# Softmax chain in place in PSUM, masks made in edge-block steps, and another spread of the type gathers

**Profiler page.** How to read it: one execution, slowest core, us unless ns; L and a number is a source line. 1 busy time by engine, 2 the same in 40 slices (tenths; PEclk the granted TensorE clock), 3 DMA queues, 4 the chain that set the end, 5 groups by cost and what they waited for, 6 DMA issues and landing times.

```text
span 1089.8 us, 26087 instructions
## 1 busy us (share of the span) xinstructions
PE 1029.4 (94%) x7400; PEld 972.2 (89%) x7400; DVE 940.5 (86%) x2645; ACT 844.0 (77%) x2550; POOL 873.6 (80%) x705
## 2 busy tenths in 40 slices
PE   5889999999999999999979799989999999999994
PEld 4779999999999999999868687878999999999993
DVE  5879888898888988889999889758999999999992
ACT  3877777777777777777768788887888888888883
POOL 5588888888888888888788888946888888888884
PEclk9999999999999999999989899998999999999997
DMA  4876666666666666666546456856666666766741
GB/s 157 303 260 223 231 236 231 236 231 231 220 234 227 229 231 231 233 225 219 189 148 219 156 200 238 301 192 180 176 188 192 199 196 199 199 199 200 201 139 43
DMA packets 121390, 227.29 MB, mean 209 GB/s; under 512 B 33587, under 2 KB 61486, under 8 KB 121184
## 3 DMA queue, kind: packets, MB, share of 16 engines
q1 hardware_dynamic: 104000, 189.54, 52.9%
q0 software_dynamic: 17248, 36.08, 10.4%
HBM read 137.84 MB, written 93.59 MB: 212 GB/s over the span
## 4 chain that ended last, share of the span: by engine, by line
PE 82%; DVE 7%; issue 5%; ACT 3%; SPq 2%; DMA 1%; DVEq 0%; POOL 0%; ACTq 0%; POOLq 0%
PE ps L992 8%; PE ps L865 7%; PE ps L844 6%; PE ps L904 5%; PE ps L905 4%; PE ps L906 4%; PE ps L858 4%; PE ps L859 4%; PE ps L860 4%; PE ps L1031 4%; PE ps L1002 2%; PE ps L1004 2%; PE ps L926 2%; PE ps L1003 2%; PE ps L972 2%
## 5 line engine op out<-in xcount | busy, mean ns | idle before, releaser
L688 POOL TENSOR_TENSOR zin<-xin,bff_row 128x1024 f32<-128x1024 f32 x98 | 233.4, 2382 | 31.9 <-DVE stat L1446 13.9
L1474 DVE SCALAR_TENSOR_TENSOR yn<-ps,r,bc 128x256 f32<-128x256 f32 x391 | 169.2, 474 | 60.8 <-PE ps L860 37.4
L865 PE MATMUL ps<-w_mix,zT 128*128 128x256 f32 x780 | 189.1, 393 | 8.0 <-DVE yn L1474 4.5
L865 PEld LDWEIGHTS ps<-w_mix,zT 128*128 128x128 f32 x780 | 147.7, 197 | 31.6 <-ACT zT L1111 8.0
L1126 ACT ACTIVATE junk<-yn 128x256 f32<-128x256 f32 x391 | 157.8, 415 | 9.5 <-DVE yn L1474 9.2
L1446 DVE BATCH_NORM_STATS2 stat<-zin 128x6 f32<-128x256 f32 x391 | 135.4, 408 | 1.9 <-issue 1.6
L730 POOL DMA_INDIRECT ty<-in_node_type_dram,src_i x98 | 103.9, 1061 | 25.7 <-issue 23.7
L742 POOL DMA_INDIRECT xs<-in_x_dram,idx x98 | 93.8, 957 | 29.6 <-issue 29.6
L766 POOL DMA_INDIRECT out_dram<-oe,idx x98 | 97.9, 999 | 24.0 <-issue 20.2
L858 PE MATMUL ps<-mix_hi,z_hi 128*128 128x256 f32 x392 | 114.2, 291 | 3.0 <-DVE z_lo L1511 3.0
L844 PE MATMUL ps<-ident,xin 128*128 128x128 f32 (+1 forms) x782 | 106.8, 282 | 8.9 <-DMA xin<-in_x_dram 8.9
(11 more groups left out here) (220 smaller groups left out, 3589.7 us busy)
## 6 DMA issues: line engine op xcount, KB each, us to landing
xin<-in_x_dram SPq DMA_DIRECT2D x97, 512.0 KB, 4.0
out_dram<-on SPq DMA_DIRECT2D x97, 512.0 KB, 3.1
xd_o<-xdT SPq DMA_DIRECT2D x49, 256.0 KB
v_o<-vT SPq DMA_DIRECT2D x49, 256.0 KB, 2.2
v<-v_o SPq DMA_DIRECT2D x49, 256.0 KB, 2.6
xd<-xd_o SPq DMA_DIRECT2D x49, 256.0 KB
abc<-a_o SPq DMA_DIRECT2D x196, 64.0 KB, 2.6
sbc<-same_o SPq DMA_DIRECT2D x49, 128.0 KB, 3.1
```

The source lines that it names most:

```text
L688: pool.tensor_tensor(z, xx, bb, ALU.add).then_inc(n_z, 1)
L865: last = mm(ps[0:np_, half(g, j), (j % 2) * D:(j % 2 + 1) * D], zT[:, g % 2, k, j * P:j * P + np_], w_mix[:, k, :], start=k == 0, stop=k = ...
L1474: last = dve.scalar_tensor_tensor(out=yn[0:np_, q, j * D:(j + 1) * D], in0=ps[0:np_, half(g, j), (j % 2) * D:(j % 2 + 1) * D], scalar=r1[0 ...
```

**Timings so far.**

- time, median of 3: 1093.58 us (1093.03 to 1094.83)
- profiled execution: time, span: 1091.44 us, 1089.8 us
- busy share of the span: PE 94%, PEld 89%, DVE 86%, ACT 77%, POOL 80%

**Computes.**

```python
def reference(x, src, dst, edge_attr_64, edge_weight, node_type_100, L0_gnn_W_qkv, L0_gnn_b_qkv, L0_gnn_W_ff, L0_gnn_b_ff, L1_gnn_embed_table, L1_gnn_W_dist, L1_gnn_b_dist, L1_gnn_W_comb, L1_gnn_b_comb):
    def _L0_gnn_ref(x, edge_index, W_qkv, b_qkv, W_ff, b_ff):
        N = 50000
        M = 12500
        H = 8
        DK = 32
        DV = 32
        DE = 256
        senders, receivers = (edge_index[0], edge_index[1])
        qkv = x @ W_qkv.T + b_qkv
        Q = qkv[:, :DK * H].reshape(N, H, DK)
        K = qkv[:, DK * H:2 * DK * H].reshape(N, H, DK)
        V = qkv[:, 2 * DK * H:].reshape(N, H, DV)
        att = jnp.einsum('mhd,mhd->mh', Q[receivers], K[senders]) * INV_SQRT_DK
        seg_max = jax.ops.segment_max(att, receivers, num_segments=N)
        e = jnp.exp(att - jax.lax.stop_gradient(seg_max)[receivers])
        denom = jax.ops.segment_sum(e, receivers, num_segments=N)[receivers]
        attention = jnp.where(denom > 0, e / denom, jnp.zeros_like(e))
        out = jax.ops.segment_sum(attention[:, :, None] * V[senders], receivers, num_segments=N)
        return out.reshape(N, H * DV) @ W_ff.T + b_ff
    def _L1_gnn_ref(node_z, node_feats, senders, receivers, edge_weight, edge_feats, embed_table, W_dist, b_dist, W_comb, b_comb):
        N = 50000
        E = 12500
        C = 256
        RBF = 64
        NUM_SPECIES = 100
        CUTOFF = 5.0
        cut = 0.5 * (jnp.cos(edge_weight * jnp.pi / CUTOFF) + 1.0)
        cut = cut * (edge_weight < CUTOFF).astype(jnp.float32)
        W = (edge_feats @ W_dist + b_dist) * cut[:, None]
        x_j = embed_table[node_z][senders]
        msgs = x_j * W
        agg = jax.ops.segment_sum(msgs, receivers, num_segments=node_feats.shape[0])
        out = jnp.concatenate([node_feats, agg], axis=1) @ W_comb + b_comb
        return out
    edge_index = jnp.stack([src, dst])
    x = _layernorm(x + _L0_gnn_ref(x, edge_index, L0_gnn_W_qkv, L0_gnn_b_qkv, L0_gnn_W_ff, L0_gnn_b_ff), axis=-1)
    x = _layernorm(x + _L1_gnn_ref(node_type_100, x, src, dst, edge_weight, edge_attr_64, L1_gnn_embed_table, L1_gnn_W_dist, L1_gnn_b_dist, L1_gnn_W_comb, L1_gnn_b_comb), axis=-1)
    return x
```

**Modification.**

- The masks (`same_c`, `next_c`, `first_c`, `last_c`) are made by VectorE in the steps of edge blocks 22, 26, 30, 34 and 38 and not in steps 58 to 61; they get memory of their own that the edge blocks do not use, and the two `tensor_scalar` masks have an accumulator.
- ScalarE copies the scores from PSUM to `ex_c`; the scans and combinations then work in place in the PSUM banks that hold the scores (`chunks_c`). The exponential is written twice, to PSUM and to `ex_c`.
- The first and last columns of the chunks are copied to `ends_c` for TensorE, and the marks of `links` are read from PSUM directly.
- TensorE's small products of the chain come after the products of their step and not ahead of them.
- Type gathers: blocks 2, 5, 8, ... take a second one (before: every odd block), and 33 remain for the steps from 58 on (before: 25). The types are converted in step 92 (before: 84) and transposed and copied in step 94 (before: 91). `split`, the share of ScalarE in the last scaling of a step, falls from 2 to 1 accordingly later. SyncE's program is not changed.

```diff
--- before.py
+++ after.py
@@ -204,8 +204,11 @@
     def sx(name, shape, dt=F32):
         return softmax.enter_context(nc.sbuf_tensor(name, shape, dt))
 
-    same_c, next_c, first_c, last_c, neg_a, neg_b = (sx(n, [RC, CH]) for n in ("same_c", "next_c", "first_c", "last_c", "neg_a", "neg_b"))
-    run_c, seg_c, ex_c, a_c = (sx(n, [RC, CH]) for n in ("run_c", "seg_c", "ex_c", "a_c"))
+    neg_a, neg_b, run_c, seg_c, ex_c, a_c = (sx(n, [RC, CH]) for n in ("neg_a", "neg_b", "run_c", "seg_c", "ex_c", "a_c"))
+    under_edges = sx("under_edges", [RC, 7 * D])
+    same_c, next_c, first_c, last_c = (sx(n, [RC, CH]) for n in ("same_c", "next_c", "first_c", "last_c"))
+    mask_sum = sx("mask_sum", [RC, 3])
+    ends_c = sx("ends_c", [RC, 2])
     softmax.close()
 
     last_pass = ExitStack()
@@ -233,9 +236,9 @@
     ze_hi, ze_lo = (z_hi[:, :, c, :].rearrange("p a (c n) -> p a c n", c=2) for c in range(DC))
     num_hi, num_lo = (z_lo[:, :, c, :].rearrange("p a (c n) -> p a c n", c=2) for c in range(DC))
     xdT, vT = (sb(n, [P, 2, 2, EB]) for n in ("xdT", "vT"))
-    qr, kr = (sb(n, [P, 2, EB]) for n in ("qr", "kr"))
+    qr = sb("qr", [P, 2, EB])
     prod = sb("prod", [P, 2 * D])
-    rest = sb("rest", [P, 13 * D])
+    rest = sb("rest", [P, 15 * D])
 
 
     s_w = sem("weights_landed")
@@ -341,6 +344,8 @@
              "running_sum", "chunk_sum", "sum_rows", "scan1", "sum_scans", "shift1", "sum_carries", "sum_columns", "sum0", "sum", "reciprocal",
              "attention")
     step = {name: k + 1 for k, name in enumerate(STEPS)}
+    c_sc = sem("scores_copied")
+    c_ends = sem("chunk_end_columns")
     c_edge = sem("chunk_ends_transposed")
     c_colp = sem("carries_in_columns")
     c_ex = sem("exponential_ready")
@@ -424,7 +429,7 @@
 
     def split(g):
 
-        return 3 if not relaxed(g + 1) else 2 if g < AFTER + B // 2 else 1
+        return 3 if not relaxed(g + 1) else 2 if g < AFTER + T - B - B // 3 else 1
 
     def within(b):
 
@@ -447,6 +452,7 @@
         eng.sem_inc(passed, 1)
 
     A, AB, C = 5, slice(5, 7), 7
+    chunks_c = ps[0:RC, AB, :].rearrange("p a n -> p (a n)")[:, 0:CH]
 
 
     @block.sync
@@ -776,10 +782,10 @@
                 senders(b + 2)
             if within(b):
                 type_gather(b)
-                if b % 2 == 1:
-                    type_gather(B + b // 2)
-            if B + B // 2 + g - AFTER in range(B + B // 2, T):
-                type_gather(B + B // 2 + g - AFTER)
+                if b % 3 == 2:
+                    type_gather(B + b // 3)
+            if B + B // 3 + g - AFTER in range(B + B // 3, T):
+                type_gather(B + B // 3 + g - AFTER)
             if inside(g - 2) and relaxed(g - 1):
                 final(g - 2)
             if g == LEAD - 4:
@@ -802,7 +808,7 @@
                 pool.wait_ge(c_mask, 4)
                 pool.wait_ge(c_step, step["chunk_maximum"])
                 pool.tensor_scalar(neg_b[:], last_c[:], FAR, -FAR, ALU.mult, ALU.add).then_inc(c_neg, 1)
-            if g == AFTER + 26:
+            if g == AFTER + 34:
                 pool.wait_ge(n_ty, 16 * T)
                 pool.tensor_copy(tyf[:], ty[:, :, 0]).then_inc(n_tf, 1)
         final(G - 2)
@@ -937,12 +943,13 @@
             last.then_inc(c_att, 1)
 
         def chunk_ends(n):
-            pe.wait_ge(c_step, step[("flags", "flag_rows", "chunk_sum")[n]])
+            pe.wait_ge(c_step, step[("flags", "links", "chunk_sum")[n]])
             if n == 0:
                 pe.wait_ge(e_q, B)
             else:
+                pe.wait_ge(c_ends, n)
                 pe.wait_ge(c_step, step[("", "chunk_maximum", "maximum_columns")[n]])
-            of = [flags[:, k:k + 1] for k in range(3)] if n == 0 else [seg_c[:, CH - 1:CH], seg_c[:, 0:1]]
+            of = [flags[:, k:k + 1] for k in range(3)] if n == 0 else [ends_c[:, 1:2], ends_c[:, 0:1]]
             for k, col in enumerate(of):
                 last = mm(ps[0:1, C, k * P:k * P + RC], col, ident[0:RC, 0:RC], start=True, stop=True)
             last.then_inc(c_edge, 1)
@@ -955,7 +962,7 @@
 
         def type_transposes():
             pe.wait_ge(n_tf, 1)
-            pe.wait_ge(c_step, step["difference"])
+            pe.wait_ge(c_step, step["attention"])
             pe.transpose(ps[0:T, A, 0:P], tyf[:], ident[:]).then_inc(s_tyt, 1)
 
         FF, ZP, MIX, AGG, AT, EMB, WD = (0, 1), 2, 3, 4, 5, 6, 7
@@ -1043,20 +1050,6 @@
         pe.wait_ge(s_wready, 2)
         for g in range(G):
             b = g - LEAD
-            if g == AFTER + 1:
-                score_chunks()
-            if g == AFTER + 4:
-                chunk_ends(0)
-            if g == AFTER + 7:
-                chunk_ends(1)
-            if g == AFTER + 9:
-                carry_columns(0)
-            if g == AFTER + 16:
-                chunk_ends(2)
-            if g == AFTER + 18:
-                carry_columns(1)
-            if g == AFTER + 33:
-                type_transposes()
             if b == 0:
                 pe.wait_ge(s_wtc, 6)
                 pe.wait_ge(s_wlo, 6)
@@ -1075,6 +1068,20 @@
                 k_product(b)
                 v_product(b)
             z_product(g, 1)
+            if g == AFTER + 1:
+                score_chunks()
+            if g == AFTER + 4:
+                chunk_ends(0)
+            if g == AFTER + 7:
+                chunk_ends(1)
+            if g == AFTER + 9:
+                carry_columns(0)
+            if g == AFTER + 16:
+                chunk_ends(2)
+            if g == AFTER + 18:
+                carry_columns(1)
+            if g == AFTER + 36:
+                type_transposes()
 
         pe.wait_ge(c_out, 16)
         pe.wait_ge(c_same, 16 * NCH)
@@ -1275,10 +1282,17 @@
                     act.activation(mix_hi[:, k, :], w_mix[:, k, :], ACT.Copy).then_inc(s_mix, 1)
             if within(b):
                 v_copy(b)
+            if g == AFTER + 2:
+                act.wait_ge(c_att, 1)
+                for par in range(2):
+                    act.wait_ge(e_xdo[par], 16 * len(range(par, B, 2)))
+                    act.wait_ge(e_vo[par], 16 * len(range(par, B, 2)))
+                act.activation(ex_c[:], chunks_c, ACT.Copy).then_inc(c_sc, 1)
             if g == AFTER + 13:
                 act.wait_ge(c_step, step["difference"])
+                act.activation(chunks_c, run_c[:], ACT.Exp, scale=SCALE).then_inc(c_ex, 1)
                 act.activation(ex_c[:], run_c[:], ACT.Exp, scale=SCALE).then_inc(c_ex, 1)
-            if g == AFTER + 33:
+            if g == AFTER + 36:
                 act.wait_ge(s_tyt, 1)
                 act.activation(ty_rows[:], ps[0:T, A, 0:P], ACT.Copy).then_inc(s_tyc, 1)
         squares(G - 1, 0)
@@ -1547,8 +1561,6 @@
             dve.wait_ge(s_tab, 1)
             dve.tensor_tensor(tab2[:, 1, :], tab[:], tab2[:, 0, :], ALU.subtract).then_inc(s_tab, 1)
 
-        scores_c = ps[0:RC, AB, :].rearrange("p a n -> p (a n)")[:, 0:CH]
-
         def in_rows(n, k):
 
             dve.wait_ge(c_edge, n + 1)
@@ -1571,6 +1583,11 @@
             dve.wait_ge(c_colp, n + 1)
             dve.tensor_copy(carry[:, n, :], ps[0:RC, C, 3 * P:3 * P + 2]).then_inc(c_step, 1)
             dve.wait_ge(c_step, step["sum_columns" if n else "maximum_columns"])
+
+        MASKS = {22: -2, 26: 0, 30: 1, 34: 2, 38: 3}
+
+        def chunk_end_columns():
+            dve.tensor_copy(ends_c[:], chunks_c[:, 0:CH:CH - 1]).then_inc(c_ends, 1)
 
         def softmax_step(k):
 
@@ -1583,27 +1600,32 @@
             elif k == 1:
                 dve.tensor_tensor(next_c[:], dcf[:, 1:CH + 1], dcf[:, 2:CH + 2], ALU.is_equal).then_inc(c_mask, 1)
             elif k == 2:
-                dve.tensor_scalar(first_c[:], dcf[:, 1:CH + 1], dcf[:, 1:2], None, ALU.is_equal).then_inc(c_mask, 1)
+                dve.tensor_scalar(first_c[:], dcf[:, 1:CH + 1], dcf[:, 1:2], None, ALU.is_equal, ALU.add, accum_out=mask_sum[:, 0:1]).then_inc(c_mask, 1)
                 dve.wait_ge(c_mask, 3)
                 dve.tensor_copy(flags[:, 0:1], same_c[:, 0:1]).then_inc(c_step, 1)
                 dve.tensor_copy(flags[:, 1:2], first_c[:, CH - 1:CH]).then_inc(c_step, 1)
                 dve.tensor_copy(flags[:, 2:3], next_c[:, CH - 1:CH]).then_inc(c_step, 1)
             elif k == 3:
-                dve.tensor_scalar(last_c[:], dcf[:, 1:CH + 1], dcf[:, CH:CH + 1], None, ALU.is_equal).then_inc(c_mask, 1)
+                dve.tensor_scalar(last_c[:], dcf[:, 1:CH + 1], dcf[:, CH:CH + 1], None, ALU.is_equal, ALU.add, accum_out=mask_sum[:, 1:2]).then_inc(c_mask, 1)
             elif k == 4:
                 dve.wait_ge(c_neg, 1)
-                dve.wait_ge(c_att, 1)
-                dve.tensor_tensor_scan(out=run_c[:], data0=neg_a[:], data1=scores_c, initial=-FAR, op0=ALU.add, op1=ALU.max).then_inc(c_step, 1)
+                dve.wait_ge(c_sc, 1)
+                dve.tensor_tensor_scan(out=chunks_c, data0=neg_a[:], data1=chunks_c, initial=-FAR, op0=ALU.add, op1=ALU.max).then_inc(c_step, 1)
             elif k == 5:
```

(42 more changed lines are left out.)

**Predicted.** GpSimd was taken to bound the node steps at 4.63 us. The sum -23.9 + 9 + 1.4 + 2 (masks) + 3 (late load), about -8.5 us, gave 1085 us, range 1077 to 1092.

**After the run.** The edit saved 1.3% of the run time.

The changed kernel takes 1079.21 us (1078.75 to 1080.10) against 1093.30 for the kernel before: 0.9869 of it, 95% interval 0.9852 to 0.9886. A second comparison on another chip gave 0.9858 (0.9841 to 0.9875).

The account below looks back on a forecast made before the run.

Parts of the forecast that it names:

- should wait less: Node steps after the edge blocks: TensorE's small products, placed after the step's main ones, wait less for VectorE; no separate size.
- the 23.9 us: Node steps, TensorE's steps 59 to 86: the 27 steps cost at least 125 us instead of 148.9, 23.9 less.
- GpSimd as what then bounds: Node steps: a step with a type gather repeats every 4.63 us on GpSimd, in 33 such steps instead of 25.
- What comes on top of the steady pace: The 27 node steps: long scans, carry steps, reciprocals, GpSimd's offsets, ScalarE's copy and second exponential add about 9 us.
- ScalarE's copy and second exponential: Node steps: these two extra ScalarE operations cost 1 us, counted within the about 9 us of additions.
- The masks in the edge steps: Edge steps: TensorE has no idle time and VectorE about 1 us, so four masks may cost 2 us together.
- The late last load: SyncE waits at its step 92 for types now copied in step 94, so the last row load starts late; about 3 us.
- -23.9 + 9 + 1.4: Softmax steps: 23.9 us saved, about 9 added back, and 1.4 for five later steps at 4.63 instead of 4.33 us.
- the prediction's own 27 steps: TensorE's own steps from the transposes of step 59 to those of step 86, 148.9 us before, 5.51 us each.

**Why the prediction came out right, and where it missed.**

The prediction was 1085 us, 8.5 less than before, in a range of 1077 to 1092. Direction and range held, but the gain is 14.1 us, two thirds more. That it fell into the range is in part luck: one term was too pessimistic by 9.5 us, and two others too optimistic by 3 each. (Below, the rows of a step are timed by TensorE's transposes of them; the edge steps run from the rows of step 30 to those of 59, the softmax steps from 59 to 92, the last stretch from there to the end.)

**The main cause.** Before, VectorE's part of the softmax ended many of the node steps, because its operations with two SBUF operands waited for GpSimd's sums. In PSUM they do not: a scan of 112x896 takes 1.99 us, not up to 4.2. With the chain put back into SBUF alone the kernel took 1089.5 us, 0.9972 of before, so by the ratios 11 of the 14 us hang on it (8.7 us of the softmax steps by the traces). In that version two equal scans took 4.21 and 3.35 us, and both ended 1.9 us after the end of the sum that they met. The page "SBUF — State Buffer" of the Trainium skill, section "Who interferes with whom", states that a VectorE instruction with two SBUF inputs contends with a GpSimd instruction that reads SBUF, and calls the port pair that they share an exclusive lock. The trace agrees: a mask that started 0.44 us after a sum of 2.39 us took 2.91 us and ended 0.96 after it, and the same mask elsewhere took 1.08.

**The second cause, which had no number of its own.** The prediction said that TensorE's small products "should wait less" and priced it only as a part of the 23.9 us by which 27 steps would come down to GpSimd's pace. With the small products ahead of the step again the kernel took 1088.9 us, 0.9976 of before: as much as the chain (8.2 us of the softmax steps by the traces). There TensorE waits 7.0 us at four small products; behind the first two, of 2.2 and 2.1 us, the granted clock fell and eight products took 3.5 us instead of 1.9.

The two shares of 11 and 12 us exceed the whole of 14.1 because the whole is what is left after losses elsewhere: in the traces the softmax steps gain 20.8 us, and the edge steps and the last stretch lose 8.0. Within the softmax steps the chain's 8.7 and the order's 8.2 leave 3.9, of which the masks that moved out are 1.6; the rest stays open. The order alone, in the kernel before, made these steps 7.2 us shorter and the kernel 6.8.

**The step that failed: GpSimd as what then bounds.** The prediction set a floor of 4.63 us for every step with a type gather, 0.3 above TensorE's 4.33 in some 32 steps, 9.5 us of its sum. GpSimd does run without idle time there, at 4.54 us a step, but TensorE keeps 4.33 from the rows of step 79 on, for 13 steps with gathers. GpSimd is far enough ahead: its sum of step 81's rows starts 11.6 us before TensorE's transposes of the same rows, that of step 91's rows still 9.5 us before. It falls behind by 0.2 us a step, and the steps with gathers end before that matters. Without those 33 gathers the kernel took 1079.4 us, as with them (in its trace 2.6 us were gained ahead of step 79 and 2.0 lost again to the clock later). The trace of before had shown it: there the rows of steps 79 to 82 came 4.33 us apart while GpSimd's sums were 5.6 to 7.1 us apart. The 4.63 was read from the next steps, 83 to 85, where GpSimd's lead had fallen from 18.9 to 9.7 us and TensorE's rows came every 4.61 to 4.63 us too. Why 9.7 us were too little there, and 8.8 enough at step 94 after the change, stays open.

**Terms that were mis-sized.** What comes on top of the steady pace in the 27 steps was set at 9 us; it is 12.0 (128.9 us less 27 times 4.33). More than half of it, 6.5 us, stands at the rows of steps 74 and 75, from two table loads of 1.28 us, two exponentials of 0.9 and the clock behind the wait; before, the same two lost 9.6 us. With an operation in place of the exponentials that needs no table load, they took 5.4 us less. ScalarE's copy and second exponential were set at 1 us of this. With the chain back in SBUF, without them, these two steps took 3.1 us less, 1.8 of it because eight products ran at 1.99 us and not at 3.78; so 1 us was too little in this trace, mostly by the clock.

The masks in the edge steps were set at 2 us together. The edge steps lost 5.0 in the trace, and 4.1 of these went when the masks were put back among the node steps. Most of the loss lies in two steps, 2.0 each: in one the first mask meets GpSimd's sum, in the other a cast on the embedding table does (1.50 us, 0.29 where it meets none), with the second mask right behind it; the cast met the sum with the masks put back too. With the masks at another place in the same steps, ahead of VectorE's copy of q, where no sum ran, the kernel took 2.4 us less. Put back among the node steps they gave 1076.3 us, 0.9858 of before, which is the changed kernel's time within the intervals: moving them was worth nothing.

**What held.** The late last load was set at 3 us. The last stretch lost 3.0 in the trace, GpSimd waited 10.0 us for the last rows, and with SyncE's wait put two steps later the kernel took 2.3 us less. The new spread of the gathers did no good: with the old spread the changed kernel took 1071.3 us (0.9825 of before), and with the old spread and masks that meet no sum 1071.9 us (0.9791 of before), the lowest ratio.

The sum, stage by stage: edge steps +2 predicted, +5.0 in the trace; softmax steps -23.9 + 9 + 1.4 = -13.5 predicted, -20.8 (-20.0 in the prediction's own 27 steps, from 148.9 to 128.9 us); last steps +3, +3.0. With 0.5 lost ahead of these the traces give -12.3, the medians of the timed executions -14.1.

**What to carry to other kernels.**

Look for the same operation with two durations in one trace: where it is longer by the rest of an instruction on another engine, one operand in PSUM, or another place in the step, takes the wait away. An engine that runs ahead should meet a slower one's results at the end of its step and not at the start, above all TensorE, whose short waits can cost more than their length by the clock (2.2 us cost 3.9 here). A busy engine does not set the pace of a stretch while its lead over the others lasts: measure the lead at both ends of the stretch. When a producer is moved later, move every in-order wait on it too, or a queue holds up loads that have nothing to do with it. And read where a gain or loss lies, stage by stage: chances of the clock of 2 to 3 us can hide a difference of that size in the whole time.

**What the runs showed of the hardware that was not expected.**

The same wait is not always followed by the same clock. In ten of the traces TensorE waited 3.43 to 3.44 us for ScalarE in step 73, in the same place of the program, with the same eight products behind it. In four of them these took 3.78, 3.68, 1.99 and 1.99 us (in this order: the changed kernel; with the old gather spread and masks and table ahead of the copy of q; with the masks there alone; with the old gather spread alone); in the other six between 3.04 and 3.78. The lines are those of TensorE's timelines:

```profile
600.78 3.78 PE L871 MATMUL ps<-w_mix,zT 128*128 128x256 f32 x8 [3.44 <-ACT zT L1118]
```

```profile
597.38 3.68 PE L871 MATMUL ps<-w_mix,zT 128*128 128x256 f32 x8 [3.43 <-ACT zT L1118]
```

```profile
599.79 1.99 PE L871 MATMUL ps<-w_mix,zT 128*128 128x256 f32 x8 [3.43 <-ACT zT L1118]
```

```profile
597.66 1.99 PE L871 MATMUL ps<-w_mix,zT 128*128 128x256 f32 x8 [3.44 <-ACT zT L1118]
```

The granted clock from 602 to 612 us was 0.76 in the first and 1.00 in the two last. Whether 1.2 or 2.4 GHz follows such a wait moved these two steps by up to 2.9 us with nothing changed in them, so a part of what separates two versions by 2 us may be this. Which of them meets it in its timed executions stays open.

The start of the last pass has two lengths as well. There TensorE comes back from a wait of 3.9 to 4.4 us at half the clock (0.50 from 720 to 730 us in the changed kernel). From its first transposes there to the first product with `agg`, the sum over a receiver's edges, it took 15.1 to 15.4 us in nine traces and 17.0 to 17.2 in five (the chain back in SBUF; the old gather spread; that with masks and table ahead of the copy of q; the masks there alone; no late gathers), and in the five the clock came back later: from 730 to 735 us it was 0.97 in the changed kernel and 0.70 without the late gathers.

A collision with GpSimd's sum is as much a matter of timing between the two engines: in the kernel before with TensorE's small products late, whose edge steps are those of the kernel before instruction for instruction, the transposes of the rows of step 42 came 13.3 us after those of step 41, and 9.2 in the kernel before. The subtraction on the embedding table took 3.23 us there and ended 0.29 after GpSimd's sum; in the kernel before it took 0.43 and met none.
